# Filler matmuls left out of the norm stages of a twelve-sublayer decoder

## What was changed

The fillers are taken out of `norm_transpose`, both the 16 at its start and the one ahead of each pair, with the PSUM bank that they wrote. The fillers of the projections stay.

```diff
         tp = st.ps("tp", [P, 4, 512])
-        unread = st.ps("unread", [P, 512])
...
                 def _(pe):
-                    keep_going(c, pe, unread[:], 16)
                     for pr in range(PAIRS):
                         pe.wait_ge(s["ready"], pr + 1)
                         if pr >= 4:
                             pe.wait_ge(s["copied"], pr - 3)
-                        keep_going(c, pe, unread[:], 1)
                         for k in range(KC):
```

## The computation

```python
def _layernorm(x, axis=-1, eps=1e-05):
    m = jnp.mean(x, axis=axis, keepdims=True)
    v = jnp.var(x, axis=axis, keepdims=True)
    return (x - m) / jnp.sqrt(v + eps)
...
x = x + _L0_attn_ref(_layernorm(x, axis=-1), ...)
x = x + _L0_xattn_ref(_layernorm(x, axis=-1), ...)
x = x + _L0_ffn_ref(_layernorm(x, axis=-1), ...)
...
x = x + _L3_ffn_ref(_layernorm(x, axis=-1), ...)
```

## Baseline

| what | value |
|---|---|
| median of three runs | 7011.06 us (7004.82 to 7014.75) |
| the profiled execution's own time | 6999.82 us |
| its span | 6998.1 us |
| mean granted TensorE clock | 0.922 |
| TensorE matmuls busy | 5539.3 us (79%) |
| VectorE busy | 3640.7 us (52%) |
| ScalarE busy | 2193.4 us (31%) |

### Its profile

The page is one execution under the profiler, slowest core; times in us unless marked ns, Lnnn a source line. Parts: engine busy times, 40 slices in busy tenths (PEclk is TensorE's granted clock), DMA queues, the critical chain, the costliest instruction groups (busy, mean ns, idle before and its releaser), DMA issues. The chain is left out here.

```text
span 6998.1 us, 74660 instructions
## 1 busy us (share of the span) xinstructions
PE 5539.3 (79%) x25520; PEld 3295.7 (47%) x25630; DVE 3640.7 (52%) x5886; ACT 2193.4 (31%) x3174; POOL 981.9 (14%) x737
## 2 busy tenths in 40 slices
PE   6777777799978448767977877787878787787999
PEld 3333332256545323324656666666665233334665
DVE  5665658811234674975546555555554555553112
ACT  3444458711162131003222222222211544441111
POOL 2010100000000112425311111111111001122001
PEclk8999999999999779989989999999989999998999
DMA  0000000000000000000000000000000000001220
GB/s 34 7 7 3 3 6 1 0 24 18 24 5 7 10 28 17 0 11 33 0 7 5 5 5 5 5 5 5 1 15 13 4 4 4 2 8 66 86 92 22
DMA packets 72577, 104.26 MB, mean 15 GB/s; under 512 B 13542, under 2 KB 56122, under 8 KB 71544
## 3 DMA queue, kind: packets, MB, share of 16 engines
q1 hardware_dynamic: 69240, 96.68, 4.1%
q0 software_dynamic: 3072, 4.25, 0.2%
HBM read 93.51 MB, written 11.53 MB: 15 GB/s over the span
## 5 line engine op out<-in xcount | busy, mean ns | idle before, releaser
L672 DVE TENSOR_REDUCE l3x_s_negmax<-l3x_s_ps 128x1 f32<-128x1024 f32 x256 | 304.3, 1221 | 129.8 <-PE l3x_s_ps L477 129.7
L1080 PE MATMUL l0x_rho<-l0x_z,l0x_sel 128*77 128x512 f32 x616 | 302.4, 615 | 76.1 <-DVE l0x_z L1044 68.6
L672 DVE TENSOR_REDUCE l0a_negmax<-l0a_ps 128x1 f32<-128x1024 f32 x256 | 304.3, 1220 | 91.6 <-PE l0a_ps L477 87.7
L1015 ACT ACTIVATE l0x_h<-l0x_feT,l0x_txb 128x1024 f32 x308 | 329.2, 1138 | 22.5 <-DVE l0x_z L1044 22.4
L642 ACT ACTIVATE l3x_s_pt<-l3x_s_ps 128x1024 f32<-128x1024 f32 x256 | 247.2, 1023 | 129.8 <-PE l3x_s_ps L537 129.4
L2703 PE MATMUL l3a_p_ps<-l3a_wsb,xT 128*128 128x512 f32 x512 | 241.1, 635 | 48.1 <-issue 39.9
L477 PE MATMUL l0a_ps<-l0a_part,l0a_qm 128*128 128x512 bf16 x472 | 161.7, 420 | 134.2 <-DVE l0a_negmax L672 79.3
L1398 DVE SCALAR_TENSOR_TENSOR x_res<-l0f_e_ps,l0f_wgt,x_res 128x256 f32<-128x256 f32 x128 | 61.9, 484 | 388.7 <-PE l0f_e_ps L1358 388.7
L477 PE MATMUL l3x_s_ps<-l3x_s_part,l3x_s_qm 128*128 128x512 bf16 x480 | 160.5, 414 | 121.8 <-DVE l3x_s_negmax L672 69.0
L1346 PE MATMUL l0f_e_ps<-xT,l0f_e_w 128*128 128x512 f32 x512 | 226.5, 597 | 10.5 <-DMA l0f_e_b<-in_l0f_b 10.5
L2914 POOL TENSOR_TENSOR l3a_i_Lm<-l3a_i_LT,l3a_masks 128x512 f32<-128x512 f32 x96 | 124.8, 1300 | 729.2 <-PE l3a_i_ps L2836 374.0
(11 more groups left out here) (867 smaller groups left out, 12231.7 us busy)
## 6 DMA issues: line engine op xcount, KB each, us to landing
l0f_e_w<-in_l0f_W SPq DMA_DIRECT2D x16, 512.0 KB, 4.3
l3f_w<-in_l3f_g SPq DMA_DIRECT2D x8, 1024.0 KB, 4.9
l3f_w<-in_l3f_u SPq DMA_DIRECT2D x8, 1024.0 KB, 7.0
l3f_w<-in_l3f_d SPq DMA_DIRECT2D x8, 1024.0 KB, 5.7
l3a_wsb<-in_l3a_w SPq DMA_DIRECT2D x9, 512.0 KB, 3.5
l0a_w<-in_l0a_wqk SPq DMA_DIRECT2D x8, 512.0 KB, 3.4
x_res<-in_x SPq DMA_DIRECT2D x1, 2048.0 KB, 8.2
l1a_qkw_cs<-in_l1a_cs SPq DMA_DIRECT2D x2, 1024.0 KB, 7.6
```

What stands on the lines that cost most here:

```text
L672: dve.tensor_reduce(negmax[:, m // HC, m % HC, :], ps[:, bank:bank + 2, :], AX.XY, ALU.max, negate=True).then_inc(s["mx_done"], 1)
L1015: last = act.activation(h[:, t % 2, k, :], feT[:, k, bass.ds(bi * S, S)], ACT.Tanh, bias=txb[:, k, bass.ds(bi * S2 + t, 1)])
L1080: last = pe.matmul(rho[0:S2, hf, :], sel[:, S2 - 1 - t:2 * S2 - 1 - t], z[:, t % 2, hf * 512:(hf + 1) * 512], start=(t == 0), stop=(t == S ...
```

## Timing with the edit

New time over old: 0.9982, so close to no change.

Side by side in 20 runs each, the kernel took 6992.38 us after the change (6983.25 to 7005.87) and 7005.51 us before (6990.97 to 7024.35). The ratio is 0.9982 with a 95% interval of 0.9975 to 0.9989, that is 12.6 us less, between 7.7 and 17.5 us. The first three runs of before had a median of 7011.06 us; 20 of them lie 5.55 us lower.

A forecast was written before the change was run, and what follows sets the result against it. It took one chain to set a norm's end: VectorE's statistics and rows, TensorE's transposes, ScalarE's copies. Norms gaining 6 to 9 us, less 3 to 5 given back, made about -4 of 7011: 7007 us, 6993 to 7021 in 8 of 10.

The forecast's parts named there:

- The early fillers end before any row is ready, and what they buy is the clock.: At each norm's start: the 16 fillers run beside VectorE's statistics; taking them out shortens nothing by itself, transposes start slower.
- A norm that met its rows at the full clock ends about 1 us later.: Norms whose transposes started at the faster level: end about 1 us later than the recorded 2613.93.
- A norm that met them at the lower clock, or lost the clock soon, ends about 1 us sooner, about eleven of them.: About eleven of fifteen transposing norms: a slow pair falls from 1.25 to about 0.8 us, the end about 1 us sooner.
- the one that the prediction worked through: Norm recorded ending at 5235.13: first pair 1.06 us after the rows, four more by 0.8 us, four copies behind.
- The norms together gain 6 to 9 us.: The fifteen norms that transpose, some of them losing: together 6 to 9 us gained.
- The stages behind the norms give back 3 to 5 us.: Projections behind norms: slower start where transposes no longer raise the clock in time, 3 to 5 us given back.
- The sum starts from 7011 us.: Whole kernel: norm gains less the give-back come to about -4 us of 7011, giving 7007 us.
- The slower way, transposes that never raise the clock and stages that start cold.: Norms gain nothing, eight following stages lose 2 us each, 7027 us; slower by over 0.2% had chance 0.11.

## Afterwards

### Why the prediction was right and where it was wrong

The cause of the measured outcome is the filler matmul ahead of each pair of tiles in the norms. It stood between rows that were ready and the transposes that needed them. At the lower clock, where TensorE is the slowest engine of the stage, a pair took 1.28 us with it and 0.85 us without; VectorE has a pair ready every 0.66 us. At the upper clock it still held TensorE at 0.65 us a pair when rows were waiting, and without it the last five copies of one norm took 2.66 us and not 3.21. With that filler alone taken out the kernel became 17.5 us faster (interval 9.8 to 24.5) and the fifteen norms 12.88 us shorter, with both kinds of filler out 12.6 us faster (7.7 to 17.5). With the 16 early fillers alone taken out it became 7.7 us slower (1.4 to 14.0; these runs fall into two groups), and with four fillers a pair 64.5 us slower.

- *The early fillers end before any row is ready, and what they buy is the clock.* Right. Taking them out alone made the fifteen norms 7.73 us longer. Once the fillers of the pairs are gone they are worth less: 12.88 us gained with the 16 kept against 9.13 and 9.56 us without, some 3.5 us over fifteen norms.
- *A norm that met its rows at the full clock ends about 1 us later.* Right: three such norms lost 1.03, 1.28 and 0.94 us, in a second trace 0.84, 0.49 and 0.98 us.
- *A norm that met them at the lower clock, or lost the clock soon, ends about 1 us sooner, about eleven of them.* Right in kind: the ten of the other norms without gamma and beta gained 11.4 us together, from -0.12 to 2.27 us each; the two with gamma and beta, where VectorE and GpSimd together have a pair ready only every 2.20 us, 0.99 us together. In the one that the prediction worked through, the gain was 1.71 us. The slow part was sized well: four slow pairs in one trace and five in another, 0.85 us each, where five of 0.8 us were forecast. The part behind it was mis-sized: the copies left every 0.53 us and not every 0.65. The prediction took the 0.65 us for the pace of VectorE and ScalarE; in this norm it was TensorE's own with a filler in each pair, for VectorE was done with all rows at 5231.52, before the five copies began at 5231.92. So taking the filler out gains at the upper clock too, which the forecast put at nothing.
- *The norms together gain 6 to 9 us.* 9.13 and 9.56 us in two traces of the changed kernel: at the upper end or just over it.
- *The stages behind the norms give back 3 to 5 us.* This step failed. The projection behind one norm, which keeps its own eight fillers, ran at a granted clock of 1.00 in 18.75 us, 18.74 before. Two other stages did lose in both traces, as forecast: one behind l1a_ln took 62.76 us for 61.10, at a clock of 0.97 for 1.00, and one behind l0f_ln 20.81 and 20.78 us for 19.72, at 0.68 for 0.73. But two gained more than that, which the step did not provide for: the one behind l3a_rms took 11.50 and 11.30 us for 13.64, at 0.82 and 0.83 for 0.68, and the one behind l3f_rms 28.90 and 28.89 us for 31.55, at 0.74 for 0.65. With the fillers of the pairs alone taken out, the stages behind l1a_ln and l3f_rms took 62.72 and 28.99 us, and with them kept and the early ones out 61.07 and 31.33 us, so these two follow the fillers of the pairs, by where in the stage the clock is up. All twelve stages right behind a norm, without the long attention stages, were 2.88 and 2.13 us shorter in the two traces. That sum is no gain to claim, since in the three other kernels it came out 0.5 to 3.2 us longer, but the 3 to 5 us of net loss were not there. Norms and these stages together give 12.0 and 11.7 us, where the runs have 12.6 us.
- *The sum starts from 7011 us.* 20 runs put the kernel before at 7005.51 us. Of the 14.6 us between 7007 and 6992.38 us, 5.5 us are this base; the other 9.1 us are the difference between a gain of 4 us forecast and one of 13.1 us by the medians, and the loss of some 4 us that did not come is the largest part of it.
- *The slower way, transposes that never raise the clock and stages that start cold.* It did not happen; all the same it is near: with the 16 early ones alone taken out one stage, a cross attention, did run at the lower clock, as told below.

The norm l3a_ln2 shows that transposes alone bring TensorE to the upper level: after 11.13 us of idle and with no other matmul, they ran 3.87 us at a granted clock of 0.50 and then at 1.00; four copies started 0.85 us apart, and the last five took 2.66 us. At 0.85 us for all eight pairs the last copy would have ended at 5218.76 + 7 x 0.85 + 0.60 = 5225.31, 1.33 us later than it did. The Trainium skill, "TensorE: Matmul & The Clock Gate", Part 4 on the transpose, states that transposes don't count as a busy engine in the way that other matmuls do, and that the full clock didn't engage for them. For these transposes of float32 against an identity the trace disagrees, and the measurement decides.

### What to carry to other kernels

A filler is free only where nothing waits behind it: put it in front of a wait that it can't outlast, and never between ready data and the instruction that uses it. Before a stage's fillers are kept or dropped as a whole, cost each by what the next instruction waits for; here one of the two kinds helped and the other hurt more. And for an effect of 0.2%, compare the stages that the edit touches between two traces, and take a second trace of the same kernel before reading anything into the others.

### What the runs showed of the hardware that was not expected

The granted clock differs between executions of one program, at the same place. The norm that had four slow pairs in one execution of the changed kernel had five in another. The long attention stage took 871.20 and 875.55 us; in its stretch from 300 to 500 us the clock was 0.95 in the first and 0.92 in the second. The Trainium skill, "TensorE: Matmul & The Clock Gate", Part 1, tells the same of the start of a kernel, that the number of slow matmuls varies from run to run; the two traces agree, with four and five slow pairs in a norm late in the kernel.

A stage can run at the lower level for almost its whole length. The cross attention of layer 1, which is the same code in all of these kernels, as a window from barrier to barrier in the changed kernel and in the one where only the 16 early fillers were taken out:

```profile
2309.47:2332.23 22.76, 19.47 (x112) 15.96 (x112) 13.97 (x64) 10.66 (x49) 0.50 (x2) 1.00 0.00 0
```

```profile
2321.21:2353.23 32.02, 29.53 (x112) 25.45 (x112) 15.01 (x64) 10.66 (x49) 0.50 (x2) 0.52 0.00 1
```

The same 112 matmuls at a granted clock of 1.00 or 0.52, and 9.3 us between them; with four fillers a pair it was 31.71 us at 0.54. The slow one began like the other, at 1.00 for its first 1.54 us; then the clock fell, and for the 30.48 us left it stayed at 0.50, with TensorE busy for 28.44 of them. The matmuls of the stage were the same, and why the clock fell in one and not in the other is not shown. The runs of the kernel without the 16 early fillers fall into two groups, four from 7003.31 to 7014.74 us and eight from 7022.17 to 7028.27 us. The medians of the groups are 17.5 us apart, so this stage could explain at most about half of it, and even that is not shown, as only one of the runs was traced, one of the slow group.
